# Column sums of W^T: summed over the chunks by accumulating DMAs in DRAM, then over partitions on TensorE

### What does this kernel compute?

```python
x = x + (einsum('bct,bcd->bdt', x, weights[subject]) + bias[subject][:, :, None])
H = einsum('btd,od->bto', x, W)
xa = einsum('btd,brd->btr', x, A[adapter])
x = x + H + einsum('btr,bor->bto', xa, Bm[adapter]) * scalings[adapter][:, None, None]
```

### What does the change do?

`scratch_sum`, a 128x1024 tensor in DRAM, takes chunk 0 of W^T by a copy, and then chunks 1 to 7 by DMAs that add to it, all issued on GpSimd's queue between its other work, each after a wait for the one before. SyncE then loads the sum into `w_sum`, which is the buffer of a result block not yet used. The matmuls of `column_sums` go; after product 6 TensorE multiplies `w_sum` by a column block of ones, in fp32. The chunks are read from DRAM, so without the identity, and the missing one is added as v is split. The columns of `ones` and `ca_diag` go from 80 to 16.

```diff
+    scratch_sum = nc.dram_tensor("scratch_sum", (P, O), FP32, kind="Internal").ap()
...
-        ones = sb("ones", [P, 3, STACK], F32R)
+        ones = sb("ones", [P, RANK], F32R)
...
-        ca_diag = sb("ca_diag", [P, STACK], FP32)
+        ca_diag = sb("ca_diag", [P, RANK], FP32)
...
+        w_sum = plain(g[:, C21]).rearrange("p a n -> p (a n)")
...
             next_x(1, O_)
+            sp.wait_ge(w_lo, 2 * N)
+            sp.wait_ge(sum_moved, 16 * CHUNKS)
+            sp.dma_start(w_sum, scratch_sum).then_inc(sum_loaded, 16)
             sp.wait_ge(a4_lo, 1)
             load_a(1)
...
+            def add_chunk(k):
+
+                if k == 0:
+                    nc.gpsimd.dma_start(scratch_sum, wt[0]).then_inc(sum_moved, 16)
+                else:
+                    pool.wait_ge(sum_moved, 16 * k)
+                    nc.gpsimd.dma_start(scratch_sum, wt[k], accum_op=ALU.add, max_dma_last_dim=4096).then_inc(sum_moved, 16)
+
...
             difference_of_a(0)
             low_a(0)
+            add_chunk(0)
             pool.wait_ge(w_loaded[2], 16)
             for k in range(KC, CHUNKS):
                 diagonal(1, k)
+                if k == KC + 1:
+                    add_chunk(1)
+            add_chunk(2)
 
             pool.wait_ge(t_ready[0], 2)
             pool.wait_ge(diag_added, CHUNKS)
             for h in range(2):
                 nc.gpsimd.tensor_tensor(B12[:, 2 * h:2 * h + 2], B22[:, 2 * h:2 * h + 2], B12[:, 2 * h:2 * h + 2], ALU.subtract).then_inc(t_ready[2], 1)
+                add_chunk(3 + h)
+            add_chunk(5)
+            add_chunk(6)
 
             pool.wait_ge(t_ready[1], 2)
             pool.wait_ge(w_lo, 8)
             for h in range(2):
                 nc.gpsimd.tensor_tensor(B21[:, 2 * h:2 * h + 2], B21[:, 2 * h:2 * h + 2], B11[:, 2 * h:2 * h + 2], ALU.subtract).then_inc(t_ready[3], 1)
+            add_chunk(7)
...
-            copy(b_now[0:ADAPTERS, HI, :], OUT[0:ADAPTERS, :, :].rearrange("a h n -> a (h n)")).then_inc(v_hi, 1)
+
+            nc.scalar.activation(b_now[0:ADAPTERS, HI, :], OUT[0:ADAPTERS, :, :].rearrange("a h n -> a (h n)"), ACT.Copy, bias=1.0).then_inc(v_hi, 1)
...
-            minus(b_now[0:ADAPTERS, LO, :], OUT[0:ADAPTERS, :, :].rearrange("a h n -> a (h n)"), plain(b_now[0:ADAPTERS, HI, :])).then_inc(v_lo, 1)
+            nc.vector.scalar_tensor_tensor(b_now[0:ADAPTERS, LO, :], OUT[0:ADAPTERS, :, :].rearrange("a h n -> a (h n)"), 1.0,
+                                           plain(b_now[0:ADAPTERS, HI, :]), ALU.add, ALU.subtract).then_inc(v_lo, 1)
...
-                if i == 0:
-                    column_sums(0, 0, 0, start=True)
-                if i == 3:
-                    column_sums(3, 0, 0)
-                if i == 4:
-                    column_sums(4, 1, 2, start=True)
-                if i == 5:
-                    column_sums(5, 1, 1)
-
+
+            pe.wait_ge(sum_loaded, 16)
+            for h in range(2):
+                nc.tensor.matmul(OUT[0:RANK, h, :], plain(ones[:, :]), w_sum[:, HALF * h:HALF * (h + 1)], start=True, stop=False, skip_group_check=True)
             pe.wait_ge(ca_spread, 1)
             pe.wait_ge(b_scaled, 1)
             for h in range(2):
-                last = nc.tensor.matmul(OUT[0:STACK, h, :], ca_diag[:, :], raw_ab[:, HALF * h:HALF * (h + 1)], start=False, stop=True, skip_group_check=True)
+                last = nc.tensor.matmul(OUT[0:RANK, h, :], ca_diag[:, :], raw_ab[:, HALF * h:HALF * (h + 1)], start=False, stop=True, skip_group_check=True)
             last.then_inc(v_summed, 1)
```

More of the change, by code:

```diff
@@ L116, in conditional_residual @@
         v_kept = sem("v_kept")
+        sum_moved = sem("sum_moved")
+        sum_loaded = sem("sum_loaded")
         stored = [sem(f"stored{p}") for p in range(2)]
@@ L675, in make_t2 @@
                 minus(B11[:, 2 * h:2 * h + 2], B22[:, 2 * h:2 * h + 2], B11[:, 2 * h:2 * h + 2]).then_inc(t_ready[1], 1)
-            for part, value in enumerate((1.0, 2.0, -1.0)):
-                nc.vector.memset(plain(ones[:, part, :]), value).then_inc(cleared, 1)
+            nc.vector.memset(plain(ones[:, :]), 1.0).then_inc(cleared, 1)
             nc.vector.memset(plain(y[:, :, :, :]), 0.0).then_inc(cleared, 1)
@@ L847, in outputs_before @@
                     output(j - 1, 3, j)
[L849 to L857, removed]
+            pe.wait_ge(cleared, 3)
             for i in range(N):
@@ L861, in _ @@
                     pe.wait_ge(a_reduced, 1)
-                    nc.tensor.matmul(BANKS[Z][:, 0, 0:2], a_sums, plain(ones[:, 0, 0:2]), start=True, stop=True).then_inc(ca_summed, 1)
+                    nc.tensor.matmul(BANKS[Z][:, 0, 0:2], a_sums, plain(ones[:, 0:2]), start=True, stop=True).then_inc(ca_summed, 1)
                 ready(0, i, first=True)
```

### Where does the old version spend its time?

How to read it: one execution, slowest core, us unless ns; L and a number is a source line. 1 busy time by engine, 2 the same in 40 slices (tenths; PEclk the granted TensorE clock), 3 DMA queues, 4 the chain that set the end, 5 groups by cost and what they waited for, 6 DMA issues and landing times.

```text
span 1629.2 us, 39863 instructions
## 1 busy us (share of the span) xinstructions
PE 1587.0 (97%) x12214; PEld 1537.4 (94%) x12214; DVE 971.6 (60%) x1637; ACT 746.3 (46%) x1691; POOL 329.6 (20%) x471
## 2 busy tenths in 40 slices
PE   4699999999999999999999999999999999999998
PEld 4599999999999999999999999999999999999998
DVE  7665665665655655655655655655655655655653
ACT  5244444444444444444444444444444444444443
POOL 4221121121121121121121121221221221221220
PEclk9899999999999999999999999999999999999999
DMA  4233333333333333333333333333333333333331
GB/s 162 82 137 110 117 114 107 117 118 106 116 120 106 114 122 106 112 124 105 113 124 104 114 124 102 116 121 104 116 118 106 115 116 110 112 116 113 109 126 72
DMA packets 91783, 185.06 MB, mean 114 GB/s; under 512 B 16586, under 2 KB 49764, under 8 KB 91772
## 3 DMA queue, kind: packets, MB, share of 16 engines
q1 hardware_dynamic: 91772, 184.92, 33.3%
HBM read 116.07 MB, written 68.79 MB: 113 GB/s over the span
## 4 chain that ended last, share of the span: by engine, by line
PE 96%; DVE 2%; DMA 1%; issue 0%; ACT 0%; SPq 0%; POOL 0%; DVEq 0%; POOLq 0%
PE bank L788 79%; PE bank L827 11%; PE bank L829 4%; PE bank L820 2%; DVE w_narrow L589 0%; DVE w_wide L589 0%; DVE raw_w L589 0%; DMA raw_w<-wt_dram 0%; DVE xs L589 0%; DMA scratch_v<-b_now 0%; DVE s_raw L589 0%; DVE s L592 0%; DVE u L693 0%; DVE raw_ab L715 0%; PE bank L881 0%
## 5 line engine op out<-in xcount | busy, mean ns | idle before, releaser
L788 PE MATMUL bank<-w_wide,xs 128*128 128x272 f32 (+1 forms) x6144 | 821.6, 287 | 23.9 <-POOL w_wide L340 15.8
L788 PEld LDWEIGHTS bank<-w_wide,xs 128*128 128x128 f32 x6144 | 785.6, 190 | 35.5 <-issue 15.7
L788 PE MATMUL bank<-w_narrow,xs 128*128 128x256 f32 x4608 | 593.8, 283 | 5.8 <-DVE w_narrow L589 5.8
L788 PEld LDWEIGHTS bank<-w_narrow,xs 128*128 128x128 f32 x4608 | 578.9, 191 | 17.2 <-issue 6.1
L827 PE MATMUL bank<-g,n_now 128*128 128x512 f32 x768 | 220.1, 395 | 0.2 <-DVE zt L589 0.2
L349 POOL TENSOR_TENSOR n_raw<-n_raw,ident 128x128 f32<-128x128 f32 x128 | 103.2, 825 | 441.3 <-DMA n_raw<-w_dram 441.3
L589 DVE TENSOR_TENSOR xs<-s_raw,xs 128x512 fp32r<-128x512 f32 x192 | 140.3, 731 | 79.7 <-ACT xs L405 79.6
L405 ACT ACTIVATE o_sb<-bank 128x512 f32<-128x512 f32 x256 | 152.5, 596 | 59.2 <-PE bank L829 59.2
L589 DVE TENSOR_TENSOR xs<-x_raw,xs 128x512 fp32r<-128x512 f32 x256 | 177.0, 691 | 3.5 <-ACT xs L405 3.5
L592 DVE TENSOR_TENSOR s_raw<-x_raw 128x512 f32<-128x512 f32 x64 | 44.5, 695 | 212.6 <-DMA x_raw<-xt_dram 212.6
L336 POOL TENSOR_TENSOR w_wide<-a_raw,w_wide 128x64 fp32r<-128x64 f32 x64 | 48.5, 758 | 602.4 <-ACT w_wide L405 602.4
(11 more groups left out here) (64 smaller groups left out, 922.8 us busy)
## 6 DMA issues: line engine op xcount, KB each, us to landing
x_raw<-xt_dram SPq DMA_DIRECT2D x128, 512.0 KB, 3.3
out_dram<-o_sb SPq DMA_DIRECT2D x128, 512.0 KB, 2.6
b_now<-scratch_b SPq DMA_DIRECT2D x384, 64.0 KB
a_raw<-at_dram SPq DMA_DIRECT2D x128, 64.0 KB, 2.3
n_raw<-w_dram SPq DMA_DIRECT2D x128, 64.0 KB, 1.9
raw_w<-wt_dram SPq DMA_DIRECT2D x4, 1024.0 KB, 7.3
b_now<-scratch_v SPq DMA_DIRECT2D x128, 12.0 KB
zt<-scratch_bias SPq DMA_DIRECT2D x128, 1.5 KB
```

The lines of the kernel that those rows point to most:

```text
L788: last = nc.tensor.matmul(banks[:, h, 0:width], xs[:, i, a, k, :], moving, start=(FIRST[i] and k == 0 and n == 0), stop=(k == KC - 1 and n ...
```

### What were the times without the change?

| what | value |
|---|---|
| time, median of 3 runs | 1631.86 us (1629.55 to 1632.58) |
| profiled execution: time, span | 1631.17 us, 1629.2 us |
| TensorE matmul busy | 1587.0 us, 97% of the span |
| VectorE, ScalarE, GpSimd busy | 60%, 46%, 20% of the span |
| granted TensorE clock, mean | 0.994 |
| chain that ended last | 96% TensorE, 2% VectorE, 1% DMA |
| TensorE busy in 0 to 25, 25 to 50, 50 to 75, 75 to 100, 100 to 125 us | 9.24, 19.17, 12.25, 22.14, 25.00 us |

### What was predicted before the run?

TensorE was taken to set the time once the loop over pairs runs, so start-up slip passes to the end: 14.6 us slip plus 1.9 us new products, 16.5 us in all, giving 1648 us, range 1637 to 1666 us.

### What happened to the run time?

The edit cost 0.74% of the run time.

| what | before | after |
|---|---|---|
| time, median | 1631.61 us (6 runs) | 1643.07 us (6 runs, 1641.51 to 1645.32) |
| ratio, 95% interval | | 1.0074 [1.0063, 1.0085] |
| profiled execution: time, span | 1631.17 us, 1629.2 us | 1644.18 us, 1641.7 us |
| TensorE matmul busy | 1587.0 us | 1581.6 us |

The account below looks back on a forecast made before the run.

Parts of the forecast that it names:

- Removing the column sums: Start-up on TensorE, not the bound there: sums of about 2 us each go away, counted as nothing.
- GpSimd's own work would be caught behind the chain: GpSimd's in-order queue, start-up: subtractions for the last W product begin at about 56 us instead of 34.41.
- The size of a step: Each accumulating transfer on GpSimd's queue: estimated 6.5 us, 1.8 times a plain 512 KB transfer's 3.6 us.
- the slip of the low halves: VectorE, start-up: last low halves end near 63.5 us instead of 48.92, so all behind slips by 14.6 us.
- The two new products: TensorE: two more fp32 products of 512 columns add 1.9 us.
- The sum would arrive in time: Sum landed near 72 us, in time for TensorE's end of the last product near 79 us.
- The way to the other side: Accumulating step costs only 3.6 us: no W-chain slip, new products hidden, about 1632 us; within 0.2% had chance 0.07.

### Why was the prediction right in direction and mechanism, and where its sum was off?

The main cause of the slowdown: of seven accumulating DMAs, each issued on GpSimd's own in-order queue after a wait for the one before, six stood ahead of GpSimd's subtraction for the last W product (product 6), and pushed it from 34.41 to 53.47 us. Its lateness reached TensorE as a 12.1 us later start of that product (70.72 instead of 58.64), and TensorE sets the time from there to the end. With only half the rows moved by each of those DMAs, the waits were shorter, and this brought the subtraction 9.2 us forward and the span of the profiled execution down by 9.2 us; the median time fell by 7.7 us, to 1635.39 us.

- **Removing the column sums was worth nothing: borne out.** TensorE's busy time fell by 5.4 us, and it then idled 24.95 us ahead of product 6. With the sum's products and TensorE's wait for them taken out as well, the time was still 1641.59 us. The removal by itself wasn't run.
- **GpSimd's own work would be caught behind the chain: right.** The subtraction was forecast for about 56 us and began at 53.47. Of its 19.1 us delay 12.0 got through to the last low halves (48.92 to 60.90 us), because the kernel before had about 7 us of slack there; the forecast had allowed for that slack.
- **The size of a step: too large.** The forecast took 6.5 us a step, 1.8 times a plain transfer's 3.6. From the second issue to the seventh the steps took (52.92 - 22.20) / 5 = 6.1 us. Over five steps that is 1.8 us less, and it is most of the 2.6 us by which the slip of the low halves was forecast too large (14.6 us, measured 12.0). That slip is the term that was mis-sized; its 2.6 us are about half of the 5 us between the 16.5 forecast and the 11.5 measured. One reason given for a dear step, that an accumulating transfer also reads its target, isn't shown: the plain copy of chunk 0, with the same 512 KB on the same queue, landed 6.0 us after its issue, beside the loads of W, and the accumulating ones 5.5 us (median).
- **The two new products would add 1.9 us: near.** They took 1.89 us in the trace, and without them the span was 1.7 us shorter. The slip of the end of v's matmuls was 79.39 - 66.02 = 13.4 us; product 6 itself had run 0.5 us faster than before (5.13 us instead of 5.62), which the forecast didn't count. Behind that the way of v through DRAM and the next matmuls gave back about 1 us of the span (12.5 us in all), which it didn't count either; the last 1 us lies between the spans of the profiled executions and the medians of the times.
- **The sum would arrive in time: right.** Its load was issued at 64.0 us and landed 3.6 us later, and TensorE came to it at 75.78 without a wait. It was in time only because product 6 was late: with chunks 4 to 7 issued behind GpSimd's subtraction, product 6 started at 62.14 us, TensorE then had to wait for the sum, ScalarE waited 9.01 us for a load queued behind it, and the time was still 1640.37 us.
- **The way to the other side** was a step as cheap as a plain 3.6 us transfer, at which nothing would slip and TensorE's shorter work would hide the two new products. That wasn't run. The nearest is the kernel with half the rows, whose steps took about 4.3 us (22.28 to 39.59 us in four steps): it was still 4.7 us slower than before. The hiding doesn't fit the traces: the removed sums ran ahead of product 6, where TensorE idled anyway, and the new products run behind it, where they cost 1.7 us of the span.

That the added traffic slowed things down is ruled out as the main cause: with the same eight DMAs, each into a region of its own and with no wait between them, the DMA engines were busier from 25 to 50 us (0.86 of the time, against 0.57) and the time fell to 1637.72 us. What kept that kernel 7 us above the one before is not fully separated. Its rows show the two new products, and VectorE's block differences done 3.8 us late: GpSimd's subtractions held VectorE for 5.4 us in one small instruction, where they had held it for about 2.6 us, a bit later, in the kernel before. No run took that hold away.

### What carries over to other kernels?

Here a serial chain of DMAs cost its full round trips on the in-order queue that waited for it, so before moving work into such a chain, list what stands behind each of its waits on that queue and how much slack that work has. Taking work from an engine that idles at that point bought nothing, even though it is the kernel's busiest engine overall. Moving the waits out of the way helped only down to the next queues that need the chain's end: that was worth 2 to 3 us of time, of 11.5.

### What did the runs show of the hardware?

An accumulating DMA from DRAM to DRAM landed 5.5 us (median) after its issue with 512 KB and 4.2 us with 256 KB. A line through the two points, an estimate, has 1.3 us per 256 KB and 2.9 us at no bytes: by it about half of such a DMA's time wouldn't shrink with its size. The plain copy of chunk 0 on the same queue, also 512 KB, took 6.0 us beside the loads of W, so these runs don't show that the adding costs time. The Trainium skill's page "DMA: Bandwidth & Descriptors", section "Anatomy of one DMA — SWDGE (gpsimd) path", has a fit of 2.0 us plus the bytes at 436 GB/s, by which 512 KB would take an estimated 3.2 us; the accumulating DMAs measured here took 2.3 us more than that, and their number is the one to go by.

Some of VectorE's instructions stood still while GpSimd subtracted. The 128x8 multiplication for `ca_diag` took 0.23 us in the kernel before, 2.78 us after the change and 7.40 us with the chunks issued late, where GpSimd's subtractions ran from 34.06 to 41.31 us. VectorE's line from the timeline of the kernel before, and from those of the kernel after the change GpSimd's instruction of that time and VectorE's:

```profile
34.18 0.23 DVE L701 TENSOR_SCALAR ca_diag<-ca_diag,ca 128x8 f32<-128x8 f32 x1
```

```profile
33.91 2.64 POOL L393 TENSOR_TENSOR raw_w<-raw_w 128x1024 f32<-128x1024 f32 x1
...
33.80 2.78 DVE L726 TENSOR_SCALAR ca_diag<-ca_diag,ca 128x8 f32<-128x8 f32 x1
```

The Trainium skill's page "SBUF — State Buffer", section "Terms", says that VectorE and GpSimd share a pair of ports, held for a whole instruction, and that "the loser **fully blocks**, it doesn't share bandwidth". The trace agrees: the two lines start 0.1 us apart and end within 0.1 us of each other, at 36.55 and 36.58 us. Not every instruction was held: VectorE's `tensor_reduce` for the adapters took 1.93 us beside GpSimd's subtraction at 22.13 us in the kernel before, and 1.84 us with no subtraction beside it, in the kernel without the waits. In the kernel after the change this costs nothing, since VectorE then idles 13.66 us anyway; in the kernel without the waits VectorE's delay is part of what remains.
